# Order within a period, and two engines for the sums of probabilities, in a fused attention and expert kernel

### Which function is being tuned?

```python
xn = layernorm(x)
q, k, v = heads(xn @ Wq), heads(xn @ Wk), heads(xn @ Wv)   # 16 heads of 64
q, k = rmsnorm(q) * q_w, rmsnorm(k) * k_w
gate = softplus(k . u_normalised / 8)                      # one for each head and key
bias = -max(i - j, 0) * softplus(omega) * slope * gate[j]  # -inf where j > i
y = softmax(q @ k.T / 8 + bias) @ v                        # for each head
out = x + concat(y) @ Wproj + experts(xn)                  # top 8 of 32 experts, 128 slots each
```

### What does the change do?

The steps at which PE, ACT and DVE do the side work of a period are moved, and the order of the XB banks with them:

- PE makes the projections of pair s + 2 at steps 0 and 2 (before: 2 and 3), the bias rows at step 1 (before: 0), the norm of the keys at step 5 (before: 6), the row sums of the first half at step 6 (before: 5). ACT's reads follow. In the order of the banks the keys' norms now stand ahead of the first half's row sums, and the queries' norms behind them.
- For each half of the norms ACT now makes Ln and Exp one after the other; before it made Ln of both halves and then Exp of both.
- ACT rounds the scaled keys off at step 7 (before: 8), and POOL makes their low part at step 8 (before: 9).
- DVE scales the keys at step 6 (before: 7) and the queries at step 8, now after the first of the four maxima of its step; the normalisation of the first half goes from step 6 to 7.
- In steps with four maxima PE makes one between the scores of the two heads, one after them, one behind the product with the values, and one at the end of the step. Before, one stood after the scores, one after the product and two at the end.
- The masks of a diagonal chunk are added for both heads behind the scores of both; before, each stood right behind its own head's scores.
- The probabilities of steps 1 to 3 are added up by DVE, those of steps 5 to 11 still by POOL.

```diff
 PREP = ["k0", "k1", "q0", "q1", "nk0", "nk1", "nq0", "nq1", "gate"]
-PERIOD = [("aug0", 1), ("aug1", 1), ("sum1", -1), ("k0", 2), ("k1", 2), ("mx", 0), ("q0", 2), ("q1", 2),
-          ("pr0", -1), ("pr1", -1), ("sum0", 0), ("nk0", 2), ("nk1", 2), ("nq0", 2), ("nq1", 2), ("mgu", 0),
+PERIOD = [("k0", 2), ("k1", 2), ("aug0", 1), ("aug1", 1), ("sum1", -1), ("q0", 2), ("q1", 2), ("mx", 0),
+          ("pr0", -1), ("pr1", -1), ("nk0", 2), ("nk1", 2), ("sum0", 0), ("nq0", 2), ("nq1", 2), ("mgu", 0),
           ("gate", 2), ("mrow", 1), ("meo", 0), ("v0", 1), ("v1", 1)]
...
                 last = mm(o, KM[b][0:MROW + 1, a, keys], QM[b][0:MROW + 1, a, q0:q0 + w], start=False, stop=not diag)
-                if diag:
-                    last = mm(ST[:, a, 0:P], ident_b, mask_kq, start=False, stop=True)
-                last.then_inc(S["scores"], 1)
+                if not diag:
+                    last.then_inc(S["scores"], 1)
+                elif a == 1:
+                    for h in range(2):
+                        mm(ST[:, h, 0:P], ident_b, mask_kq, start=False, stop=True).then_inc(S["scores"], 1)
...
                         pe.wait_ge(S["cross_lo_in"], CROSS * (s + 1))
+                    maxima = MAXIMA.get(i, ()) if nxt else ()
                     score_chunk(s, 0, i)
+                    if len(maxima) == 4:
+                        max_chunk(s + 1, maxima[0])
                     score_chunk(s, 1, i)
-                    maxima = MAXIMA.get(i, ()) if nxt else ()
-                    for g in maxima[0:1]:
-                        max_chunk(s + 1, g)
+                    if maxima:
+                        max_chunk(s + 1, maxima[-3 if len(maxima) == 4 else 0])
                     if i > 0:
...
                         values_product(s - 1, NC - 1)
-                    for g in maxima[1:2]:
-                        max_chunk(s + 1, g)
-                    if i == 0 and nxt:
+                    if maxima:
+                        max_chunk(s + 1, maxima[-2 if len(maxima) == 4 else 1])
+                    if i == 0 and prep:
+                        project(s + 2, 1)
+                    if i == 1 and nxt:
                         bias_rows(s + 1)
...
                     if i == 2 and prep:
-                        project(s + 2, 1)
+                        project(s + 2, 0)
                     if i == 3:
                         moe_step(s, i)
-                    if i == 3 and prep:
-                        project(s + 2, 0)
                     if i == 4 and s > 0:
                         project_out(s - 1)
-                    if i == 5:
+                    if i == 5 and prep:
+                        head_norm(s + 2, 1)
+                    if i == 6:
                         row_sums(s, 0)
-                    if i == 6 and prep:
-                        head_norm(s + 2, 1)
                     if i == 7 and prep:
...
                         gate(s + 2)
-                    for g in maxima[2:]:
-                        max_chunk(s + 1, g)
+                    if len(maxima) == 4:
+                        max_chunk(s + 1, maxima[3])
                     if i == 9 and nxt:
...
                     fn(SQ[:, t, c * CH:(c + 1) * CH], o, ACT.Ln, bias=eps[:, 0:1]).then_inc(S["rs_ln"], 1)
-                for c in range(2):
-                    o = XB[:, use(f"n{'qk'[t]}{c}", p)[0], :]
                     act.wait_ge(S["rs_ln"], done + c + 1)
...
                     exponentials(s, i)
-                    if i == 0 and nxt:
+                    if i == 0 and prep:
+                        take_projection(s + 2, 1)
+                    if i == 1 and nxt:
                         take_bias(s + 1)
+                    if i == 1 and prep:
+                        square(s + 2, 1)
                     if i == 1 and s > 0:
...
                     if i == 2 and prep:
-                        take_projection(s + 2, 1)
+                        take_projection(s + 2, 0)
                     if i == 3:
...
                     if i == 3 and prep:
-                        square(s + 2, 1)
-                        take_projection(s + 2, 0)
-                    if i == 4 and prep:
                         square(s + 2, 0)
...
                         split_values(s + 1)
-                    if i == 5:
+                    if i == 5 and prep:
+                        inverse_rms(s + 2, 1)
+                    if i == 6:
                         inverse_sums(s, 0)
-                    if i == 6 and prep:
-                        inverse_rms(s + 2, 1)
                     if i == 7 and prep:
                         inverse_rms(s + 2, 0)
+                    if i == 7 and prep:
+                        round_off(s + 2, 1)
                     if i == 8:
                         silu(s)
-                    if i == 8 and prep:
-                        round_off(s + 2, 1)
                     if i == 9 and prep:
...
                     dve.sem_inc(free, 1)
+
+            def add(s, i):
+
+                jb, c, q0, w, _ = STC[i]
+                done = NA * s + ADDED.index(i)
+                if jb == 1:
+                    dve.wait_ge(S["pv_done"], NC * s + i)
+                wait(dve, S["sums_added"], done)
+                dve.wait_ge(S["probs_ready"], 2 * NC * s + 2 * i + 2)
+                sums = PS[:, :, q0:q0 + w]
+                v.tensor_tensor(sums, sums, probs(s, i), ALU.add).then_inc(S["sums_added"], 1)
...
                     maxima = MAXIMA.get(i, ()) if nxt else ()
-                    for g in maxima[0:2]:
+                    for g in maxima[0:1]:
                         max_chunk(s + 1, g)
-                    if i == 0 and nxt:
+                    if i == 6 and prep:
+                        scale(s + 2, 1)
+                    if i == 8 and prep:
+                        scale(s + 2, 0)
+                    for g in maxima[1:2]:
+                        max_chunk(s + 1, g)
+                    if i == 1 and nxt:
                         take_bias(s + 1)
...
                         gate_vector(s + 2)
+                    for g in maxima[2:3]:
+                        max_chunk(s + 1, g)
                     if i == 4 and s > 0:
...
                         add_projection(s - 1)
-                    if i == 6:
+                    if i == 7:
                         normalise(s, 0)
-                    if i == 7 and prep:
-                        scale(s + 2, 1)
-                    if i == 8 and prep:
-                        scale(s + 2, 0)
-                    for g in maxima[2:]:
+                    for g in maxima[3:]:
                         max_chunk(s + 1, g)
+                    if i in ADDED and i <= HALF_DONE:
+                        add(s, i)
                     if i == 9:
...
                         scatter(s - 1, 0)
-                    if i in ADDED:
+                    if i in ADDED and i > HALF_DONE:
                         add(s, i)
...
                         split_values(s + 1)
-                    if i in (9, 10) and s + 2 < NPAIR:
-                        low(s + 2, 10 - i)
+                    if i in (8, 10) and s + 2 < NPAIR:
+                        low(s + 2, 1 if i == 8 else 0)
                     if i == 11 and s + 3 < NPAIR:
```

### What did one profiled run look like?

How to read it: one execution, slowest core, us unless ns; L and a number is a source line. 1 busy time by engine, 2 the same in 40 slices (tenths; PEclk the granted TensorE clock), 3 DMA queues, 4 the chain that set the end, 5 groups by cost and what they waited for, 6 DMA issues and landing times.

```text
span 886.0 us, 11786 instructions
## 1 busy us (share of the span) xinstructions
PE 771.8 (87%) x3778; PEld 464.0 (52%) x3778; DVE 464.9 (52%) x1217; ACT 448.1 (51%) x909; POOL 456.2 (51%) x314
## 2 busy tenths in 40 slices
PE   2638698989899898989989998989899998989993
PEld 2424555546475555547464655546464655555542
DVE  6664545555635555553555455553655555556512
ACT  2323255565545555563655465555555565654350
POOL 1020265556555655555465645546565556555672
PEclk9856599999969999997999899999999999999997
DMA  5180520708052260707043160806153251607004
GB/s 147 50 178 2 125 58 10 168 7 168 14 125 57 55 128 13 163 8 168 15 101 82 25 152 7 172 10 146 36 115 68 58 125 24 148 7 169 22 6 101
DMA packets 42041, 71.60 MB, mean 81 GB/s; under 512 B 6747, under 2 KB 27995, under 8 KB 41980
## 3 DMA queue, kind: packets, MB, share of 16 engines
q1 hardware_dynamic: 35324, 66.00, 33.4%
q0 software_dynamic: 6144, 4.72, 3.1%
q10 hardware_dynamic: 512, 0.13, 0.1%
HBM read 14.17 MB, written 5.65 MB: 22 GB/s over the span
## 4 chain that ended last, share of the span: by engine, by line
PE 77%; DVE 17%; DMA 2%; issue 2%; POOL 1%; ACT 1%; DVEq 0%; POOLq 0%; ACTq 0%; SPq 0%
PE AV L462 16%; PE SM L431 11%; PE ST L446 7%; PE XB L401 7%; PE ST L447 6%; PE XB L409 4%; PE XB L362 3%; PE XB L471 3%; PE XB L364 3%; PE XB L363 3%; PE XB L506 3%; PE XB L418 3%; DVE qk L903 3%; DVE gate_work L874 2%; PE XB L489 2%
## 5 line engine op out<-in xcount | busy, mean ns | idle before, releaser
L1222 POOL TENSOR_TENSOR prob_sums<-prob_sums,probs 128x1024 f32<-128x1024 f32 (+3 forms) x160 | 277.0, 1731 | 236.7 <-ACT probs L752 182.1
L941 DVE CUSTOM_DVE_ANT_0 causal_scores<-SM,causal_of_max 128x128 bf16<-128x128 f32 (+3 forms) x256 | 123.2, 487 | 124.1 <-PE SM L431 123.9
L431 PE MATMUL SM<-KM,QM 96*128 96x512 f32 (+3 forms) x384 | 159.5, 452 | 15.0 <-DVE row_max_halves L944 7.1
L752 ACT ACTIVATE probs<-ST 128x512 f32<-128x512 f32 (+3 forms) x320 | 132.6, 463 | 74.8 <-PE ST L449 50.5
L446 PE MATMUL ST<-cross 128*128 128x512 f32 (+3 forms) x384 | 152.5, 398 | 0.1
L944 DVE TENSOR_REDUCE row_max_halves<-SM 128x1 f32<-128x512 f32 x128 | 88.5, 692 | 104.2 <-PE SM L431 102.0
L431 PEld LDWEIGHTS SM<-KM,QM 96*128 96x128 f32 x384 | 72.7, 196 | 130.0 <-DVE row_max_halves L944 51.6
L447 PE MATMUL ST<-QM,KM 97*128 97x512 f32 (+3 forms) x384 | 136.8, 356 | 0.0
L462 PE MATMUL AV<-probs,v 128*64 128x512 f32 (+3 forms) x640 | 134.7, 501 | 0.0
L1188 POOL TENSOR_TENSOR qk_lo<-qk,qk_hi 128x1024 f32<-128x1024 f32 x32 | 75.6, 2362 | 29.9 <-ACT qk_hi L682 29.9
L446 PEld LDWEIGHTS ST<-cross 128*128 128x128 f32 x384 | 77.3, 201 | 24.4 <-issue 11.6
(11 more groups left out here) (137 smaller groups left out, 1190.3 us busy)
## 6 DMA issues: line engine op xcount, KB each, us to landing
cross<-qk_hi SPq DMA_DIRECT2D x64, 256.0 KB, 5.5
cross<-qk_lo SPq DMA_DIRECT2D x64, 256.0 KB, 6.8
KM<-qk_hi SPq DMA_DIRECT2D x32, 256.0 KB, 3.8
QM<-qk_hi SPq DMA_DIRECT2D x32, 256.0 KB, 4.9
w_gate_up<-in_gup SPq DMA_DIRECT2D x16, 192.0 KB, 6.8
w_raw<-in_w SPq DMA_DIRECT2D x16, 128.0 KB, 6.2
w_down<-in_dwn SPq DMA_DIRECT2D x16, 96.0 KB, 6.7
token_table<-attn_out_T SPq DMA_DIRECT2D x1, 1280.0 KB, 5.7
```

The lines of the kernel that those rows point to most:

```text
L431: mm(SM[:, g % 2, 0:w], QM[b][0:MROW, a, ib * P:(ib + 1) * P], KM[b][0:MROW, a, j0:j0 + w], start=True, stop=True).then_inc(S["max_scores" ...
L752: fn(probs(s, i)[:, a, :], ST[:, a, 0:w], ACT.Exp).then_inc(S["probs_ready"], 1)
L941: v.tensor_tensor_reduce(biased[:, g % 2, 0:w], SM[:, g % 2, 0:w], causal[:, CH - w:CH], 1.0, NEG, ALU.add, ALU.max, o).then_inc(S["max_ta ...
L1222: g_.tensor_tensor(sums, sums, probs(s, i), ALU.add).then_inc(S["sums_added"], 1)
```

### How long did it take before?

| | before |
|---|---|
| median of 3 runs | 885.82 us (877.75 to 889.35) |
| the profiled execution | 887.82 us, span 886.0 us |
| mean granted clock of PE | 0.932 |
| busy: PE, PE weight load | 771.8 us (87%), 464.0 us (52%) |
| busy: DVE, ACT, POOL | 464.9, 448.1, 456.2 us (52%, 51%, 51%) |
| chain that ended last | PE 77%, DVE 17%, DMA 2%, issue 2%, POOL 1%, ACT 1% |
| PEclk, 40 slices | 9856599999969999997999899999999999999997 |

### Faster or slower?

New time over old: 0.9656, so faster.

| | before | after |
|---|---|---|
| median | 884.37 us (877.75 to 889.35) | 853.89 us (848.37 to 862.75) |
| ratio of the times | | 0.9656, 95% interval 0.9603 to 0.971 |
| profiled execution | 887.82 us, span 886.0 us | 848.37 us, span 846.3 us |
| PE busy, and idle (span less busy) | 771.8 us, 114.2 us | 769.6 us, 76.7 us |
| DVE busy, POOL busy | 464.9 us, 456.2 us | 498.3 us, 397.5 us |

A forecast was written before the change was run, and what follows sets the result against it. The prediction took PE to bound the kernel, so only its waits and the clock could change: 885.8 us, less 28 us of bank waits, plus 4 us for late maxima, gives 862 us, between 842 and 882.

The forecast's parts named there:

- faster by over 2%: Outcome for the whole kernel given chance 0.64, against 0.28 for within 2% and 0.08 for slower.
- Half of the 57 us of waits for banks goes, 28 us less.: PE's XB waits at second norm, expert's first product, bias rows: half goes (28 us), half moves to row sums or expert's product.
- The bias rows come a step later: On PE, bias rows waited 19.5 us for the gate's bias; their later step was counted within the 28 us gain.
- The diagonal masks only move.: Masks of diagonal chunks on PE: only their place changes; no time was priced for them.
- I charge 4 us for maxima that come late: DVE's new additions make row maxima reach PE late: 4 us in all added to the time.
- the estimate of 2.2 us a period: DVE's added work: 1536 columns a period, three 512-column operations at 745 ns each, 2.2 us estimated.
- With less idling such stretches may be fewer or fall elsewhere.: Half-clock stretches of PE: less idling may change their number or place, widening the range some 10 us each way.
- the long stretch that the prediction saw at 404 us: PE granted half its clock at 404 us, after a window in which it had idled 1.5 us.
- The 10 us allowed for this in the range: Widening of the forecast range by some 10 us each way for half-clock stretches that change in number or place.

### Why the prediction of 862 us held, and which of its steps did not

The prediction was 862 us (842 to 882), faster by over 2% likeliest; 853.89 us was measured against 884.37 us. The total was near and several terms were not: two gains that it did not count (14 us by the spread of the maxima, 7 us by the masks) stand against a loss of 13 us in a move that it took for a gain and 12 us that the clock took. That these cancel is luck.

**The main cause.** PE bounds the kernel, and the change shortens an undisturbed period (the distance of two starts of an instruction that occurs once in each, at full clock) from 48.43 us to 45.40 us, 42 us over 14 periods; a lower granted clock gives 12 us of that back. Of the 41 us that the product of span and clock fell (827 to 786), putting one part back at a time showed 24 us for moving the norms, the scale and the first half's row sums apart, 14 us for spreading the maxima over the step, 7 us for adding the masks of both heads together, and minus 13 us for moving the bias rows and projections. By the undisturbed period the same parts are 1.97, 0.93, 0.4 to 0.9 and minus 1.10 us of the 3.03 us. The additions on DVE are 0.09 us longer by the period; by the product they are 7 us longer, but there the many half-clock stretches of the run without them stand in the comparison. Some 0.3 to 0.8 us a period are left, which no run isolates: how the parts act together, and ACT's Ln and Exp one after the other.

**"Half of the 57 us of waits for banks goes, 28 us less."** The prediction added up PE's waits for banks at the second norm, the expert's first product and the bias rows. With the wait that came in their place they fell from 65.2 to 30.2 us, 35 us against 28: the size was near. But the 57 us still held a wait of 6.9 us at the start that did not go. The mechanism at the norms is only in part the one given: with the norms, the scale and the row sums alone put back the kernel took 871.9 us, PE was idle for 22.9 us more, and there it waited for the row maxima (17.5 us against 2.7) and for those banks no more than after. The prediction looked at who freed the bank, and not at what else stands in line on DVE, on whose order both depend.

**"The bias rows come a step later", counted as a gain.** This step failed, and it is the dearest of the misses. With the bias rows and the projections alone put back the kernel took 816.2 us, 38 us less than with the whole change. Right behind the bias rows stand the row sums of the second half, which need the bank that ACT has just begun to read, and wait 13.5 us in all, 0.96 us a period where the bias rows left in place wait 0.27; the period is 1.10 us longer with the move, 0.7 us of it by these waits, and it meets more half-clock stretches (four against one). The prediction let the waits move to the first half's row sums or the expert's product; they moved to the second half's, which the order of the banks shows (aug0, aug1, sum1 are neighbours, two banks take turns).

**"The diagonal masks only move."** This step failed too, by 7 us. A score product right behind a mask holds PE for 0.25 us instead of 0.17, and no list of waits shows it. The spread of the maxima, 14 us, was not priced at all: with it alone undone PE was idle for 13.9 us more, waiting for DVE. The rows were there: the weight loads of the maxima waited 51.6 us for DVE's maxima before (8.9 us after). The Trainium skill says on the page "Perfetto Trace Analysis", section "Identifying the Most-Contended Engine", that the share of time in which products are busy is no good measure of how close PE is to its limit, since pipelined products look smaller in the trace. The trace agrees: of two kernels with the spread of the maxima undone, the one with the masks put back too has the same busy share of PE, 90%, and a span 9.9 us longer.

**"I charge 4 us for maxima that come late" because of DVE's additions.** They cost PE next to nothing: the undisturbed period with the additions on POOL is 45.31 us against 45.40. DVE spends 33.3 us on them in all, near the estimate of 2.2 us a period, and waits 0.8 us for ACT ahead of them. Nor do they shorten an undisturbed period, though with them alone put back on POOL the kernel took 888.7 us. That went with the clock: 0.867 to 0.889 instead of 0.911 to 0.929. In the kernel with the bias rows back too, putting the additions on POOL made 818.7 us out of 816.2, at a clock of 0.944 to 0.954. So it is not the additions by themselves that lower the clock.

**"With less idling such stretches may be fewer or fall elsewhere."** They did not cost less: before the runs had a clock of 0.924 to 0.945, after 0.911 to 0.929. In the profiled runs, between 150 us and the last period, there were two long stretches (13.5 us) and five short ones (3.5 us) before, and four long ones after. Nor is idling needed for one: the long stretch that the prediction saw at 404 us began at 397.5 us, and the four after began with PE at work without a gap. Span less span times clock is some 55 us before and 67 us after. The 10 us allowed for this in the range were about the right size, and they fell on the dear side.

### What carries over to other kernels?

When one engine bounds a kernel of equal periods, measure the period at full clock from an instruction that occurs once in it, and multiply the span by the granted clock; two versions are compared by these before their times are, since two kernels here whose undisturbed periods differ by 0.09 us were 35 us apart through the clock. Use both, as the product comes out low where half-clock stretches are many. Put each part of a mixed change back alone: one part was worth minus 38 us and hid behind the others. When a product is moved in a ring of two banks, look at its neighbour in the ring too, and at everything that stands in line on the engine that frees the bank.

### What did the runs show of the hardware that was not expected?

In the changed kernel the granted clock fell from 2.4 to 1.2 GHz four times between 150 us and the last period. Each fall came 2.8 to 3.0 us after the start of the gate's 16 products of two columns (L409), while PE had no idle time in the record. In the profiled runs of the other kernels every half-clock stretch of over 13 us from 140 us to the last period also began some 2 to 4 us after the start of these products; many periods had the products and no such stretch. One of the four, PE's timeline and the windows around it:

```profile
273.05 1.95 PE L409 MATMUL XB<-u_pair,qk 128*128 128x2 f32 x16
```

```profile
273.00:276.00 3.00, 3.00 (x27) 2.67 (x27) 1.03 (x4) 1.25 (x3) 3.00 (x3) 0.98 0.00 0
276.00:280.00 4.00, 4.00 (x18) 3.04 (x15) 0.61 (x2) 1.19 (x5) 3.92 (x3) 0.50 0.03 6
```

The Trainium skill, "TensorE: Matmul & The Clock Gate", section "What's actually happening", says that the throttled state is the default and that activity releases it. If what the record counts as busy were that activity, the clock should have stayed up here; it fell with PE at a busy share of 1.00. That the gate's products set the falls off was not tried by a run.

The stretches fall in step with the period. With one in it, the period of 45.31 us became 51.2 us and repeated so nine times in a row; with periods of 46.33 us (the maxima put back) every second period had one, five times, and with periods of 47.37 us (the norms put back) every fourth, 194.5 us apart. Periods of 44.3 us met one stretch after the first period, whichever engine made the additions; periods of 45.40 us met four. Why the kernels of 45.31 and 45.40 us differ so, and why just these distances repeat, is left open.
